# Seven key decays per head, made by VectorE instead of GpSimd, in a two-layer decoder

### Which function is being tuned?

```python
g = jnp.exp(-jax.nn.softplus(g) * jnp.exp(A_log))
q = _l2norm(q) * DK ** (-0.5)
k = _l2norm(k)
def step(S, inp):
    qt, kt, vt, gt, bt = inp
    S = S * gt[..., None]
    pred = jnp.einsum('bhk,bhkv->bhv', kt, S)
    delta = (vt - pred) * bt[..., None]
    S = S + kt[..., None] * delta[:, :, None, :]
    o = jnp.einsum('bhk,bhkv->bhv', qt, S)
    return (S, o)
S, o = jax.lax.scan(step, S0, (q, k, v, g, beta))
```

### What was edited?

The seven key decays leave GpSimd's program. In VectorE's program each stands right behind the query decay of its level, with the same operands, shapes, waits and signals. GpSimd keeps two operations per head, the values times beta and an addition of the softplus.

```diff
+            def key_decays(h, n):
+
+                bs = LEVELS[n]
+                hi = (k_d if n == 0 else k_tot[:, N - N // (bs // 2):][:, 0:N // bs])
+                hi = hi.rearrange("p (n two) -> p n two", two=2)[:, :, 1:2].to_broadcast([P, N // bs // 2, bs])
+                v = k_khat.rearrange("p (n two s) -> p n two s", two=2, s=bs)[:, :, 0, :]
+                if n:
+                    dve.wait_ge(s["fk_ev"], h * 7 + n)
+                dve.wait_ge(s["p_mm"], h * 7 + n + 1)
+                dve.tensor_tensor(v, v, hi, ALU.mult).then_inc(s["fk_ev"], 1)
...
                 if 0 <= h + 1 < H:
                     take_pairs(h + 1, 1 - slot, 0)
                     query_decays(h + 1, 1 - slot, 0)
+                    key_decays(h + 1, 0)
...
                 if 0 <= h + 1 < H:
                     query_decays(h + 1, 1 - slot, 5)
+                    key_decays(h + 1, 5)
                     take_pairs(h + 1, 1 - slot, 5)
                     next(base)
...
                 if 0 <= h + 1 < H:
                     next(base, None)
                     query_decays(h + 1, 1 - slot, 6)
+                    key_decays(h + 1, 6)
                 if 0 <= h + 2 < H:
                     begin_khat(h + 2)
                     level_decays(h + 2)
...
             def step(h):
 
                 if 0 <= h + 1 < H:
-                    key_decays(h + 1, 0)
-                    key_decays(h + 1, 1)
-                    key_decays(h + 1, 2)
                     scaled_values(h + 1)
-                    key_decays(h + 1, 3)
-                    key_decays(h + 1, 4)
-                    key_decays(h + 1, 5)
                 if 0 <= h + 2 < H:
                     softplus(h + 2)
-                if 0 <= h + 1 < H:
-                    key_decays(h + 1, 6)
```

More of the change, by code:

```diff
@@ L1755, in step @@
                     query_decays(h + 1, 1 - slot, 1)
+                    key_decays(h + 1, 1)
                 if 0 <= h + 2 < H:
@@ L1759, in step @@
                     query_decays(h + 1, 1 - slot, 2)
+                    key_decays(h + 1, 2)
                     take_pairs(h + 1, 1 - slot, 2)
@@ L1765, in step @@
                     query_decays(h + 1, 1 - slot, 3)
+                    key_decays(h + 1, 3)
                 if 0 <= h + 2 < H:
@@ L1770, in step @@
                     query_decays(h + 1, 1 - slot, 4)
+                    key_decays(h + 1, 4)
                 if 0 <= h - 1 < H:
@@ L1854, in scaled_values @@
                 pool.tensor_tensor(k_vb, k_qkv[:, 2, :], k_beta, ALU.mult).then_inc(s["vb_done"], 1)
[L1856 to L1865, removed]
             def softplus(h):
```

### What does the profiler show before the change?

How to read it: one execution, slowest core, us unless ns; L and a number is a source line. 1 busy time by engine, 2 the same in 40 slices (tenths; PEclk the granted TensorE clock), 3 DMA queues, 4 the chain that set the end, 5 groups by cost and what they waited for, 6 DMA issues and landing times.

```text
span 2245.3 us, 37188 instructions
## 1 busy us (share of the span) xinstructions
PE 1529.4 (68%) x15840; PEld 899.4 (40%) x15840; DVE 1486.7 (66%) x2122; ACT 1000.1 (45%) x1162; POOL 358.1 (16%) x254
## 2 busy tenths in 40 slices
PE   3425555660445999961658888888888788876497
PEld 0101111120323555521235555555555555554257
DVE  6669999949541111123388999999999999973411
ACT  3232222211201333310656777777777777744320
POOL 0000000000062000054022222222222222230000
PEclk9957868785677999985988999999999999988697
DMA  6312333310123555522011122111111221111000
GB/s 225 136 40 94 112 104 120 113 38 0 48 80 125 166 173 171 165 90 67 19 43 44 48 48 48 34 44 45 48 48 44 48 48 46 31 40 30 0 0 19
DMA packets 168085, 159.33 MB, mean 71 GB/s; under 512 B 74968, under 2 KB 139928, under 8 KB 166384
## 3 DMA queue, kind: packets, MB, share of 16 engines
q1 hardware_dynamic: 163312, 144.36, 21.4%
q0 software_dynamic: 4608, 12.59, 1.8%
HBM read 118.84 MB, written 38.08 MB: 70 GB/s over the span
## 4 chain that ended last, share of the span: by engine, by line
PE 31%; DVE 25%; issue 8%; ACT 8%; POOL 4%; DMA 2%; SPq 0%; POOLq 0%; DVEq 0%; ACTq 0%
PE ps L523 6%; PE ps L610 6%; DVE arena L1661 5%; DVE arena L1591 4%; PE ps L573 3%; PE ps L935 3%; PE ps L572 2%; DVE y_acc L1726 2%; DVE y_acc L1724 2%; POOL arena L1838 2%; POOL xe_scratch L1831 2%; PE ps L717 1%; ACT arena L1125 1%; PE ps L948 1%; PE ps L942 1%
## 5 line engine op out<-in xcount | busy, mean ns | idle before, releaser
L470 PE MATMUL ps<-arena,ident 128*128 128x512 f32 x256 | 173.8, 816 | 172.4 <-DVE arena L1428 172.4
L1865 POOL TENSOR_TENSOR arena<-arena 128x512 f32<-128x512 f32 x112 | 163.9, 1464 | 620.2 <-PE ps L717 555.8
L610 PE MATMUL ps<-x_T,arena 128*128 128x512 f32 x384 | 181.3, 616 | 31.4 <-ACT arena L1125 15.9
L1553 DVE TENSOR_TENSOR arena<-arena,ps 48x384 f32<-48x384 f32 x32 | 17.8, 556 | 265.1 <-PE ps L523 265.1
L1661 DVE TENSOR_TENSOR arena<-arena 128x1024 f32<-128x1024 f32 x112 | 181.4, 1619 | 5.8 <-PE ps L722 4.9
L1591 DVE SCALAR_TENSOR_TENSOR arena<-arena,par 128x1024 f32<-128x1024 f32 x96 | 135.2, 1409 | 64.7 <-ACT arena L1125 63.0
L470 PEld LDWEIGHTS ps<-arena,ident 128*128 128x128 f32 x256 | 54.0, 233 | 292.3 <-DVE arena L1428 189.0
L1021 ACT ACTIVATE arena<-arena,a_neg 128x1020 f32<-128x1020 f32 x64 | 73.2, 1145 | 215.9 <-DVE arena L1422 215.8
L1422 DVE TENSOR_TENSOR_SCAN arena<-arena 128x1024 f32<-128x1024 f32 x64 | 146.1, 2283 | 1.5 <-ACT arena L1021 1.5
L523 PE MATMUL ps<-arena 128*128 128x384 f32 (+1 forms) x384 | 135.0, 502 | 2.0 <-ACT arena L1074 1.0
L1831 POOL DMA_INDIRECT xe_scratch<-x_tok,arena x48 | 48.4, 1008 | 472.0 <-DVE arena L1527 457.6
(11 more groups left out here) (287 smaller groups left out, 3484.8 us busy)
## 6 DMA issues: line engine op xcount, KB each, us to landing
arena<-bc_scratch SPq DMA_DIRECT2D x64, 512.0 KB, 4.5
arena<-diag_scratch SPq DMA_DIRECT2D x32, 512.0 KB, 5.4
arena<-in_w_gu SPq DMA_DIRECT2D x34, 368.0 KB, 3.1
xe_scratch<-arena SPq DMA_DIRECT2D x12, 1024.0 KB, 5.2
arena<-xe_scratch SPq DMA_DIRECT2D x32, 384.0 KB, 3.7
ye_scratch<-arena SPq DMA_DIRECT2D x32, 384.0 KB, 2.7
arena<-in_w_d SPq DMA_DIRECT2D x34, 256.0 KB, 3.1
arena<-beta_scratch SPq DMA_DIRECT2D x16, 512.0 KB, 4.0
```

The costliest lines, as they stand in the source:

```text
L470: mm = pe.matmul(ps[:, 4 * (1 - l) + 2 * e + hf, :], ident[:], mb_yc[:, e, hf * HALF:(hf + 1) * HALF], start=(n == 0), stop=(n == DS - 1))
L610: mm = pe.matmul(ps[:, bank + hf, :], w, x[:, hf * HALF:(hf + 1) * HALF], start=(n == 0), stop=(n == len(lhs_rhs) - 1))
L1865: pool.tensor_tensor(v, v, hi, ALU.mult).then_inc(s["fk_ev"], 1)
```

### How fast was the old version?

| | before |
|---|---|
| median of 3 runs | 2250.37 us (2244.51 to 2252.14) |
| profiled execution, its span | 2247.13 us, 2245.3 us |
| TensorE matmuls busy | 1529.4 us (68%) |
| VectorE busy | 1486.7 us (66%) |
| ScalarE busy | 1000.1 us (45%) |
| GpSimd busy | 358.1 us (16%) |
| VectorE busy from 1340 to 2020 us | 618.53 of 680 us |
| GpSimd busy from 1340 to 2020 us | 186.57 of 680 us |

### What did the forecast say?

VectorE was taken as nearest its limit, busy 618.53 of 680 us. A convolution 5.0 us later in fourteen steps adds 70 us, the busy time nearly cancelling: about 2322 us, 8 times in 10 between 2285 and 2345 us.

### Faster or slower?

The kernel now needs 2.9% more time.

The change made the kernel slower: 2314.96 us median (2311.13 to 2316.06, four runs) against 2250.08 us in the same session, ratio 1.0289 with a 95% interval of 1.0267 to 1.0311. The forecast was 2322 us, within 2285 to 2345.

What follows compares the result with a forecast made beforehand.

Steps and rivals of the forecast that it cites:

- The load of VectorE: In the loop over the heads, VectorE's busy time grows by about 1 us per head, which alone would be 16 us.
- the excess of the query decays and of three convolution taps per head: Extra VectorE time beside GpSimd's multiplies: 0.41 us on seven decays, 0.27 us on three taps, 3.7 us per head, part staying.
- the other outcome that the forecast named: Slack in TensorE and ScalarE hides the late wait, the shared slowdown disappears: near 2235 us; chance of over 0.3% faster 0.07.
- The chain behind the transposes: From TensorE's key transposes to ScalarE's copies, for which VectorE waits: 13.7 us of work, starting the convolution 5.0 us later.
- the key projection: TensorE's work right behind the key transposes, taken at 3.67 us, entered as 3.7 us.
- fourteen steps: The steps with all these stages, each with the convolution 5.0 us later, 70 us in all.

### Why was the prediction right, and where it was not?

**The main cause is the place of one multiply, not the load.** The forecast said that the key decay of the last level, made by GpSimd 6.7 us ahead of VectorE's query decay of that level, would now wait for VectorE's turn, and that TensorE, ScalarE and the convolution on VectorE stand in order behind it. That is what happened. With all seven key decays on VectorE and only the last one moved ahead of a part of the block inverse, the kernel took 2231.99 us; behind the query decay, as the change has it, 2314.96 us. With that one multiply alone moved it took 2324.73 us, with the other six alone moved 2230.52 us. With none moved and GpSimd's last one merely held until the query decay was done it took 2333.52 us. VectorE was busy 1468.8 to 1475.0 us in all five of these kernels, fast and slow, so its load does not tell them apart.

**The load of VectorE: wrong in sign.** The forecast was about 1 us more busy time per head, 16 us in all. Measured is 15.4 us less over the span (1471.3 against 1486.7 us), although the 112 multiplies add 78.5 us. It gives back 93.9 us, and the forecast had counted 59 us at most: the excess of the query decays and of three convolution taps per head. The query decays fell from 181.4 to 137.5 us. The taps, of which there are nine per head, fell from 208.8 to 185.0 us. Some 26 us more came from other instructions, most of it from the block inverse's instructions on 64x50 elements, which had stood beside GpSimd's multiplies: 64 of them took 38.5 us before and 18.5 us after. The kernel with six levels moved shows what the relief is worth without the late level: 2230.52 us against 2252.59 us, 22 us faster. So the other outcome that the forecast named, 2235 us, had the relief right and was wrong only in that slack would hide the wait.

**The chain behind the transposes: 13.7 us forecast, 16.06 us measured.** The term that failed is the key projection, taken at 3.7 us. TensorE idled 5.56 us ahead of it, the granted clock was 0.58 of full speed over transposes and projection, most of it at the lower of its two levels, and the eight matmuls took 5.97 us. With TensorE kept busy through that idle time the clock stayed at 1.00, the projection took 3.60 us, and the chain from the transposes (1527.96) to the convolution (1541.24) took 13.28 us, near the forecast sum. The kernel then took 2295.07 us; by the two ratios (1.0289 and 1.0209) that is 18 us less than the change, although the added matmuls cost time in the last heads. Over the twelve heads in the middle a head took 60.10 us instead of 62.35 us, and 56.35 us with the last key decay moved ahead. So of the 6.00 us per head between the late and the early place the clock is about 2.25 us, 27 us over twelve heads, and the late order the other 3.75 us, an estimate from one trace of each kernel. The Trainium skill's page "TensorE: Matmul & The Clock Gate", section "What's actually happening", says that the array runs at 1.2 or 2.4 GHz and that the lower level follows idle time; the clocks of 0.58 behind 5.56 us of idle time and of 1.00 behind 0.83 us agree with it.

**Two misses offset each other.** In one step in the middle of the loop, the convolution came 63.38 us after the one of the head before (1489.38 to 1552.76), 4.48 us more than the 58.90 us of such a step before (1464.26 to 1523.16); forecast were 5.0 us. The chain was 2.4 us longer than assumed, and VectorE's way from the convolution to query decay 6 was 2.89 us shorter (45.45 us against 48.34 us), where the forecast had let it cancel. Averaged over twelve heads a head grew by 4.10 us, 49 us in all. The forecast had 5.0 us in fourteen steps, 70 us (its sum gives 2320 us, where it wrote 2322). Two of the fourteen lie ahead of those twelve, in a stretch that grew by 8.5 us. The steps behind the twelve, which the forecast left out although TensorE waits for the key decay twice more there (5.56 and 4.66 us), added 10 us. So 2322 us was near 2314.96 us partly by offsetting errors.

### What carries over to other kernels?

Before an operation is moved to another engine, look at where in that engine's order it will stand and who waits for it there: here one of seven multiplies moved per head cost some 83 us by its place, and the other six gained 22 us. When an engine would wait longer in every turn of a loop, price what stands behind it for TensorE at the lower clock as well. And count as relief every instruction that ran beside the removed ones, small ones too.

### What did the runs show of the hardware that had not been expected?

VectorE and GpSimd did not share the time of their multiplies: whichever began first kept its own length, and the other ended late by nearly all of what was left. From the timeline of the kernel before:

```profile
1498.32 1.22 DVE L1661 TENSOR_TENSOR arena<-arena 128x1024 f32<-128x1024 f32 x1
1498.38 2.07 POOL L1865 TENSOR_TENSOR arena<-arena 128x512 f32<-128x512 f32 x1 [3.51 <-PE ps L722]
...
1505.86 1.04 POOL L1865 TENSOR_TENSOR arena<-arena 128x512 f32<-128x512 f32 x1
1506.00 0.97 DVE L1726 TENSOR_TENSOR y_acc<-y_acc 64x50 f32<-64x50 f32 x1
...
1552.19 1.08 POOL L1865 TENSOR_TENSOR arena<-arena 128x512 f32<-128x512 f32 x1 [6.42 <-PE ps L717]
...
1552.42 1.93 DVE L1661 TENSOR_TENSOR arena<-arena 128x1024 f32<-128x1024 f32 x1
```

The subtraction of 64x50 (L1726), 0.20 us by itself, ended at 1506.97 us, 0.07 us after GpSimd's multiply. The query decay begun 0.23 us into another took 1.93 us, where it takes 1.21 us alone. And GpSimd's at 1498.38, begun 0.06 us into an undisturbed query decay, took 2.07 us instead of 1.04. In all three the later one took 0.13 us less than its own length and the whole of what was left of the first. The Trainium skill's page "SBUF — State Buffer", section "SBUF: two separate sides", says that a VectorE instruction with two inputs from SBUF and a GpSimd instruction that reads SBUF take one pair of ports in turn, for a whole instruction each; the trace agrees but for these 0.13 us. Summed over the span, VectorE's own 112 multiplies cost it 78.5 us and gave back 93.9 us (78.5 and the 15.4 us by which its busy time fell): for the engine that is nearer its limit, doing the work itself was here cheaper than standing beside it. Part of this came from when the two met, and not from who did the work: with all seven left on GpSimd and only the last one held until the query decay was done, VectorE was busy 1468.8 us, 17.9 us less than before, 10.9 us of it on the 64x50 instructions (27.6 against 38.5 us).
